# Rearranged head of an attention and expert kernel: loads over two queues, weights and late norms in later turns, products of zeros

**Profile.** One profiled execution on the slowest core, in us unless ns is written; L12 is line 12 of the kernel. 1 busy time (PEld: TensorE's weight loads), 2 busy tenths in 40 slices (PEclk: granted clock), 3 DMA queues, 4 the chain that ended last, 5 costly groups with the idle time before them and its releaser, 6 DMA issues.

```text
span 222.9 us, 4917 instructions
## 1 busy us (share of the span) xinstructions
PE 189.6 (85%) x1610; PEld 139.7 (63%) x1610; DVE 172.6 (77%) x456; ACT 146.7 (66%) x277; POOL 94.0 (42%) x177
## 2 busy tenths in 40 slices
PE   0650979899799999999999998779969989999992
PEld 0330657667567777777777784457847858787871
DVE  5559796976788989989899995237777688787781
ACT  8373315767567676776776868865947976777661
POOL 8429901895546647466475566721111000000000
PEclk9999988999999999999999999999979999999999
DMA  3387303032331331322312300100000010010011
GB/s 79 92 256 229 94 23 92 12 105 68 82 102 45 93 92 47 104 62 76 97 42 80 88 4 4 29 6 24 4 1 0 3 49 0 0 47 0 0 49 47
DMA packets 23735, 12.97 MB, mean 58 GB/s; under 512 B 4696, under 2 KB 23400, under 8 KB 23712
## 3 DMA queue, kind: packets, MB, share of 16 engines
q1 hardware_dynamic: 23616, 12.65, 20.5%
q0 software_dynamic: 96, 0.03, 0.1%
HBM read 3.86 MB, written 1.05 MB: 22 GB/s over the span
## 4 chain that ended last, share of the span: by engine, by line
PE 55%; DVE 18%; issue 10%; ACT 6%; SPq 5%; DMA 3%; POOL 2%; DVEq 0%; ACTq 0%; POOLq 0%
DVE sb_mx L754 6%; PE psum L942 6%; PE psum L903 4%; PE psum L924 3%; PE psum L860 3%; PE psum L863 3%; PE psum L861 3%; PE psum L843 3%; PE psum L844 3%; PE psum L845 3%; PE psum L852 3%; DMA sb_x<-in_x 2%; PE psum L910 2%; PE psum L900 2%; PE psum L945 2%
## 5 line engine op out<-in xcount | busy, mean ns | idle before, releaser
L754 DVE TENSOR_REDUCE sb_mx<-psum 128x2 f32<-128x512 f32 (+1 forms) x96 | 62.9, 679 | 9.7 <-PE psum L910 5.9
L565 ACT ACTIVATE sb_probs<-psum 128x512 f32<-128x512 f32 x96 | 55.6, 604 | 19.1 <-PE psum L924 18.0
L420 POOL TENSOR_SCALAR_AFFINE_SELECT sb_probs<-sb_probs 128x256 f32<-128x256 f32 (+1 forms) x96 | 45.0, 483 | 36.9 <-ACT sb_probs L565 36.3
L645 DVE TENSOR_TENSOR sb_probs<-sb_probs,psum 128x512 f32<-128x512 f32 x32 | 21.9, 684 | 11.1 <-ACT sb_probs L509 10.8
L509 ACT ACTIVATE sb_probs<-psum 128x512 f32<-128x512 f32 x36 | 21.5, 599 | 13.2 <-PE psum L845 13.1
L903 PE MATMUL psum<-sb_qk_op 96*128 96x256 bf16 x128 | 26.0, 286 | 0.0
L900 PE MATMUL psum<-sb_fut,sb_id_b 128*128 128x256 bf16 x64 | 18.4, 287 | 8.4 <-issue 6.9
L924 PE MATMUL psum<-sb_qk_op 128*128 128x256 bf16 x128 | 24.4, 272 | 0.9 <-ACT sb_probs L565 0.7
L652 DVE TENSOR_TENSOR sb_hid_l<-sb_probs,sb_hid_h 128x512 fp32r<-128x512 f32 x36 | 24.7, 686 | 0.3
L515 ACT CAST sb_hid_h<-sb_probs 128x512 fp32r<-128x512 f32 x36 | 22.2, 616 | 2.9 <-DVE sb_probs L645 2.9
L942 PE MATMUL psum<-sb_probs,sb_v_op 128*32 128x256 f32 x256 | 20.5, 391 | 0.8 <-ACT sb_o_raw L540 0.8
(11 more groups left out here) (113 smaller groups left out, 402.0 us busy)
## 6 DMA issues: line engine op xcount, KB each, us to landing
sb_qk_op<-sb_qk SPq DMA_DIRECT2D x96, 64.0 KB
sb_ctx<-in_ctx_t SPq DMA_DIRECT2D x8, 128.0 KB, 2.3
sb_num<-sb_o_raw SPq DMA_DIRECT2D x8, 128.0 KB, 2.1
out<-sb_o_raw SPq DMA_DIRECT2D x4, 256.0 KB, 2.3
sb_x<-in_x SPq DMA_DIRECT2D x3, 256.0 KB, 5.8
sb_probs<-in_rup_t SPq DMA_DIRECT2D x1, 512.0 KB, 5.8
sb_probs<-in_rdown SPq DMA_DIRECT2D x1, 512.0 KB, 6.2
sb_x<-in_x SPq DMA_DIRECT2D x2, 128.0 KB, 2.4
```

What stands on the lines that cost most here:

```text
L420: nc.gpsimd.affine_select(out=v, in_=v, compare_op=ALU.is_ge, fill=0.0, base=0, pattern=[[0, v.shape[1]], [1, P]], channel_multiplier=-1). ...
L565: nc.scalar.activation(probs[g][:, u * BANK:(u + 1) * BANK], psum[:, BANK_S + n % SB, :], ACT.Exp, scale=float(DH) ** -0.5).then_inc(s_exp, 1)
L645: nc.vector.tensor_tensor(hid[buf[k]], gel[buf[k]], psum[:, 3 + k % 2, :], ALU.mult)\
L754: nc.vector.tensor_reduce(dst, src, AX, ALU.max).then_inc(m_max, 1)
```

**Timings so far.**

| What | Before |
|---|---|
| median of 3 runs | 227.21 us (225.5 to 228.1) |
| the profiled execution: its own time, its span | 224.78 us, 222.9 us |
| mean granted TensorE clock | 0.984 of full |
| busy: TensorE, VectorE, ScalarE, GpSimd | 189.6, 172.6, 146.7, 94.0 us |
| chain that ended last | PE 55%, DVE 18%, issue 10%, ACT 6%, SPq 5%, DMA 3%, POOL 2% |

**Computes.**

```python
def layer(x, ctx):                                   # x, ctx: 8 x 256 x 128, float32
    a = layernorm(x)
    q, k, v = a @ Wq.T + bq, ctx @ Wk.T + bk, ctx @ Wv.T + bv   # 16 heads of 8
    w = softmax(causal(q @ k.T / sqrt(8)))
    x = x + (w @ v) @ Wo.T + bo
    t = layernorm(x).reshape(-1, 128)
    p = softmax(t @ router_w.T)                      # 16 experts, the 4 most probable kept, not renormalised
    gate = keep_top4(p)
    shared = sum_s(gelu(t @ shared_up[s].T) @ shared_down[s].T)          # 2 of width 64
    routed = sum_r(gate[r] * gelu(t @ routed_up[r].T) @ routed_down[r].T)  # 16 of width 64
    return x + shared + routed
```

**Patch.**

- The first loads go over two queues: x, the identity, Wq and bq and all of the rest of x on SyncE's, and Wk, bk and the contexts of batches 0 and 1 on ScalarE's. Of the first half of batch 0's operand copies, ScalarE issues three of six.
- Contexts have three buffers instead of two and are loaded a turn ahead.
- The expert weights have tiles of their own instead of lying in the probabilities' tiles. They are loaded at the start of turn 2, and split in thirds in turns 3 and 4; the gate spreader is split in turn 4.
- Of the norms of x, the third part keeps its statistics in turn 0 and is applied in unit 3 of turn 1; the fourth and fifth have statistics and application in turns 2 and 3. The residual's addition for the last tiles moves from turn 2 to turn 3, the product for the value bias from the end of turn 0 to turn 1.
- TensorE multiplies zeros: ten products of 512 columns before its first work, sixteen at the end of turn 0.
- Zero and one fills change engine and order; ScalarE's zero fills write half as many, wider elements.

```diff
+        xn_units = {(0, 9): 1, (1, 6): 2, (2, 5): 3, (3, 5): 4}
+        late_x = {2: 3, 3: 4}
+        add_bo_units = {(2, 2): 0, (2, 5): 1, (2, 8): 2, (3, 8): 3}
+        w_units = {(3, 1): ("up", 0), (3, 4): ("up", 1), (3, 7): ("up", 2), (4, 1): ("dn", 0), (4, 4): ("dn", 1), (4, 7): ("dn", 2)}
...
-            for dst, src in ((wq_sb, wq_t), (wk_sb, wk_t), (bq_sb, bq), (bk_sb, bk)):
+            for dst, src in ((wq_sb, wq_t), (bq_sb, bq)):
                 sp.dma_start(dst[:, :], src).then_inc(w_in, 16)
+            for q in range(1, len(X_PARTS)):
+                load_x(q)
...
+                    if (c, half) == (0, 0) and n % 2 == 1:
+                        continue
                     sp.dma_start(qk_op[side][pair_rows[n], heads, :, :], qk[rows, a:b + 1:b - a, :]).then_inc(op_in[half], 16)
...
-                    for q in range(2, len(X_PARTS)):
-                        load_x(q)
+                if turn.at == 2:
                     for dst, src in ((up_f[:, 0:P], sup_t), (up_f[:, P:NCH * P], rup_t), (dn_f[:, 0:E], sdown),
...
+            act.dma_start(wk_sb[:, :], wk_t).then_inc(w_in, 16)
+            act.dma_start(ctx[0][:, :], ctx_t[:, 0:S]).then_inc(ctx0_in, 16)
+            act.dma_start(bk_sb[:, :], bk).then_inc(w_in, 16)
+            act.dma_start(ctx[1][:, :], ctx_t[:, S:2 * S]).then_inc(ctx1_in, 16)
...
+            def operands_0():
+                act.wait_ge(zeros_set[0], 2)
+                act.wait_ge(qk_lo, 1)
+                for n, (a, b) in enumerate(PAIRS):
+                    if n % 2 == 1:
+                        act.dma_start(qk_op[0][pair_rows[n], 0:H // 2, :, :], qk2[0][0:P // 2, a:b + 1:b - a, :]).then_inc(op_in[0], 16)
...
+                    if t == 0 and turn.at in late_x:
+                        stats_1(late_x[turn.at])
+                    if t == 3 and turn.at in late_x:
+                        apply_1(late_x[turn.at])
+                    if (turn.at, t) == (1, 3):
+                        apply_1(2)
...
+            def warm_up(n):
+                for _ in range(n):
+                    mm(psum[:, BANK_M + 2, :], warm[:, 0:P], warm[:, :], start=True, stop=True)
...
                 if turn.at == 0:
-                    pe.wait_ge(c_in, 16 * 9)
-                    pe.wait_ge(bv_spread, 1)
-                    mm(psum[:, BANK_B, 0:E], bv_all[:, :], wo_sb[:, :], start=True, stop=True).then_inc(bv_ps, 1)
-                    pe.wait_ge(bo_done, 1)
+                    warm_up(16)
...
+            pe.wait_ge(warm_set, 1)
+            warm_up(10)
             pe.wait_ge(id_in, 16)
             pe.wait_ge(w_in, 64)
             attention(pe, turn_of)
```

More of the change, by code:

```diff
@@ L132, in xattn_moe_kernel @@
         halfs = sb("halfs", [P, NTT], F32)
-        ctx2 = [sb(f"ctx{s}", [E, S], F32) for s in range(2)]
+        ctx = [sb(f"ctx{n}", [E, S], F32) for n in range(3)]
         qk2 = [sb(f"qk{s}", [P, 6, S], BF16) for s in range(2)]
@@ L144, in xattn_moe_kernel @@
         probs = [sb(f"probs{g}", [P, J * S + J * P], F32) for g in range(G)]
-        up_f, dn_f = probs[2][:, 0:NCH * P], probs[3][:, 0:NCH * E]
+        up_f, dn_f = sb("up_f", [E, NCH * P], F32), sb("dn_f", [P, NCH * E], F32)
+        warm = sb("warm", [P, BANK], BF16)
         o_raw = sb("o_raw", [P, G, S], F32)
@@ L188, in xattn_moe_kernel @@
         x_in = [sem(f"x_in{q}") for q in range(len(X_PARTS))]
-        id_in, w_in, c_in, ff_in = sem("id_in"), sem("w_in"), sem("c_in"), sem("ff_in")
+        id_in, w_in, c_in, ff_in, warm_set = sem("id_in"), sem("w_in"), sem("c_in"), sem("ff_in"), sem("warm_set")
         zero_set, half_set, ones_set, ones_in, v_ones_set = (sem("zero_set"), sem("half_set"), sem("ones_set"),
@@ L196, in xattn_moe_kernel @@
         w_hi, w_lo, spr_set = sem("w_hi"), sem("w_lo"), sem("spr_set")
-        ctx_in, ctx1_in = sem("ctx_in"), sem("ctx1_in")
+        ctx0_in, ctx1_in, ctx_in = sem("ctx0_in"), sem("ctx1_in"), sem("ctx_in")
         qk_ps, qk_hi, qk_less = sem("qk_ps"), sem("qk_hi"), sem("qk_less")
@@ L279, in projection, with xn_bank @@
             return turn if t == unit and turn.batch(0) is not None else None
-        xn_units = {(0, 9): 1, (1, 4): 2, (1, 7): 3, (1, 10): 4}
+        xn_units = {(0, 9): 1, (1, 6): 2, (2, 5): 3, (3, 5): 4}
+        late_x = {2: 3, 3: 4}
+        add_bo_units = {(2, 2): 0, (2, 5): 1, (2, 8): 2, (3, 8): 3}
+        def xn_bank(q):
+            return BANK_PV - q % 2 if q < 3 else BANK_A
+        WTHIRD = NCH // 3 * P
+        w_units = {(3, 1): ("up", 0), (3, 4): ("up", 1), (3, 7): ("up", 2), (4, 1): ("dn", 0), (4, 4): ("dn", 1), (4, 7): ("dn", 2)}
+        w_order = {at: n + 1 for n, at in enumerate(w_units)}
         users = {
@@ L309, in load_x, with load_ctx @@
                 sp.dma_start(x2[:, tiles, :], x_v[:, tiles, :]).then_inc(x_in[q], 16)
-            def load_ctx(c, side, done):
-                start = c * S
-                sp.dma_start(ctx2[side][:, :], ctx_t[:, bass.ds(start, S)]).then_inc(done, 16)
+            def load_ctx(c):
+                sp.wait_ge(v_ps, count(c - 2))
+                sp.dma_start(ctx[c % 3][:, :], ctx_t[:, S * c:S * c + S]).then_inc(ctx_in, 16)
             load_x(0)
             sp.dma_start(id_f[:, :], ident).then_inc(id_in, 16)
-            for dst, src in ((wq_sb, wq_t), (wk_sb, wk_t), (bq_sb, bq), (bk_sb, bk)):
+            for dst, src in ((wq_sb, wq_t), (bq_sb, bq)):
                 sp.dma_start(dst[:, :], src).then_inc(w_in, 16)
+            for q in range(1, len(X_PARTS)):
+                load_x(q)
             def operands(c, side, half):
@@ L340, in turn_of @@
                 c = turn.batch(0)
-                if c is not None and not (isinstance(c, int) and c < 2):
-                    sp.wait_ge(v_ps, count(c - 1))
-                    load_ctx(c, turn.side(0), ctx_in)
                 if isinstance(c, int) and c == 0:
-                    load_ctx(0, 0, ctx_in)
-                    load_x(1)
-                    load_ctx(1, 1, ctx1_in)
                     sp.wait_ge(hrow_zero, 1)
@@ L378, in turn_of @@
                     operands(c, turn.side(0), 0)
+                    if 2 <= c + 1 < NB:
+                        load_ctx(c + 1)
                 c = turn.batch(1)
@@ L393, in _ @@
         def _(pool):
+            nc.gpsimd.memset(warm[:, :], 0.0).then_inc(warm_set, 1)
             nc.gpsimd.memset(zero[:, :], 0.0).then_inc(zero_set, 1)
@@ L396, in _ @@
             nc.gpsimd.memset(ones_b[:, :], 1.0).then_inc(ones_set, 1)
-            nc.gpsimd.memset(rden_h[:, :], 0.0).then_inc(pads_set, 1)
-            for half in range(2):
-                nc.gpsimd.memset(m_parts[half][:, :, MROWS:, :].bitcast(F32), 0.0).then_inc(pads_set, 1)
             nc.gpsimd.memset(hrow[:, :], 0.0).then_inc(hrow_zero, 1)
@@ L407, in rstd_1, with lo_part @@
                 nc.gpsimd.tensor_tensor(rs1[:, tiles], var1[:, tiles], halfs[:, tiles], ALU.pow).then_inc(rstd1, 1)
-            def lo_part(dst, full, high, n=slice(None)):
+            def lo_part(dst, full, high, n):
                 return nc.gpsimd.tensor_tensor(dst[:, n], full[:, n], high[:, n].bitcast(F32), ALU.subtract)
@@ L455, in turn_of @@
                             select(c, n)
[L456 to L460, removed]
+                    if (turn.at, t) in add_bo_units:
+                        add_bo(add_bo_units[turn.at, t])
+                    if (turn.at, t) == (0, 9):
+                        rstd_1(2)
+                    if t == 1 and turn.at in late_x:
+                        rstd_1(late_x[turn.at])
+                    if (turn.at, t) in w_units:
+                        which, n = w_units[turn.at, t]
+                        pool.wait_ge(w_hi, w_order[turn.at, t])
+                        lo_part(*((up_l, up_f, up_h) if which == "up" else (dn_l, dn_f, dn_h)), slice(WTHIRD * n, WTHIRD * (n + 1)))\
+                            .then_inc(w_lo, 1)
                     p = projection(turn, t, QK_TICK + 1)
@@ L463, in turn_of @@
                         project(p)
+                    if (turn.at, t) == (0, QK_TICK + 1):
+                        for side in range(2):
+                            nc.gpsimd.memset(v_op[side][:, :, :, :], 1.0).then_inc(v_ones_set, 1)
                     c = turn.batch(4)
@@ L476, in turn_of @@
                     nc.gpsimd.memset(g_parts[:, :, 2:, :].bitcast(F32), 0.0).then_inc(g_zero, 1)
[L477 to L481, removed]
+                    nc.gpsimd.memset(spr[:, :].bitcast(F32), 0.0).then_inc(spr_zero, 1)
             pool.wait_ge(half_set, 1)
@@ L485, in _ @@
             rstd_1(0)
-            nc.gpsimd.memset(qk_op[0][:, H // 2:H, :, :].bitcast(F32), 0.0).then_inc(zeros_set[0], 1)
+            nc.gpsimd.memset(rden_h[:, :], 0.0).then_inc(pads_set, 1)
+            for half in range(2):
+                nc.gpsimd.memset(m_parts[half][:, :, MROWS:, :].bitcast(F32), 0.0).then_inc(pads_set, 1)
             rstd_1(1)
-            nc.gpsimd.memset(spr[:, :].bitcast(F32), 0.0).then_inc(spr_zero, 1)
```

(72 more changed lines are left out.)

**Predicted.** Bound at first by a chain of loads and operand copies, then by TensorE with VectorE close behind. 227.2 - 3 - 1.5 + 1.5 = 224.2 us; predicted 223.9 us as the early gain could be larger, range 220.0 to 227.3.

**After the run.** Run time went up by 1.0%.

The changed kernel takes 227.13 us (median of 19 runs, 224.45 to 228.85), the kernel before 224.71 us (median of 19 runs, of which three stand in the table of before). The ratio is 1.0104, with a 95% interval of 1.0071 to 1.0137: 1% slower. Some executions of a kernel come out slower as a whole; medians here are over all of its runs and ratios over the others alone, so the two can differ by about half a per cent. The profiled execution took 227.41 us, with a span of 225.6 us and a mean granted clock of 0.953 (before: 224.78, 222.9 and 0.984).

A forecast was written before the change was run, and what follows sets the result against it.

The forecast's parts named there:

- The early gain: Start of the kernel: turn 1 begins 3 us earlier, at about 20 us, and takes 11.3 us instead of 12.8.
- What is given back: Turns 2 to 4: late norms overflowing VectorE in turns 2 and 3, plus weight work and loads, cost 1.5 us in all.
- The normalisation's length: VectorE in turns 2 and 3: normalising four tiles of x takes 2.49 us, less where GpSimd is quieter.
- The other side: Slow zeros until 23.3 us, turn 2 stalled behind weights, VectorE overfilled in turns 2 and 3: 230 us; slower 0.09.
- The weights: Weight work on ScalarE and GpSimd in turns 3 and 4, loads ahead of turn 2's operands: within the 1.5 us charged.

**Why the prediction was wrong.**

The forecast was 1.5% faster (227.2 to 223.9 us); the change is 1.04% slower by the ratio (224.71 to 227.13 us by the medians). The main cause: the normalisations of late x, moved into turns 2 and 3. With them alone put back the kernel took 222.67 us, 4.5 us less than the changed one (4.2 by the ratios to the kernel before) and 0.85% less than the kernel before. That 227.13 us lies just under the upper end of the forecast range, 227.3, is luck: the sum started from 227.2 us, the median of three runs, where 19 runs of the kernel before gave 224.71.

- **The early gain: about right in sum, wrong in its parts.** Forecast were 3 us at the start of turn 1 and 1.5 us within it, 4.5 together. Turn 1 started 0.96 us earlier (22.84 to 21.88 us), since the zeros, begun at 16.98 us, ended only at 22; but it took 8.4 us instead of 12.8, and turn 2 started 5.4 us earlier. The zeros were no part of this gain: without any of them turn 2 started 1.13 us earlier still, and the kernel took 224.36 us (ratio 1.0024 to the kernel before).
- **What is given back: this step failed.** The prediction set VectorE's 10.27 busy us against a stretch of 12.20, added the norms, let each turn overflow by half of at most 1.4 us, and charged 1.5 us in all. Measured were 3.17 us in turn 2, 3.51 in turn 3 and 0.66 in turn 4, 7.3 in all. The stretch wasn't a turn, which lasted 13.65 and 14.96 us, but that error made the load look worse, not better: in turn 2 VectorE had 3.2 us to spare (10.42 busy of 13.65) and got 3.67 more to do, 0.4 us too much, and in turn 3 its 14.95 busy us would still have fitted into 14.96. What failed is the budget itself. VectorE's program has the four tiles at one place. They are a block of 2.5 to 2.9 us behind which the reductions and the split of the maxima stand (the next reduction began at 38.93 us, right behind the block of 36.48), and TensorE stood for 2.31 and 2.04 us before the transposes of that block. Time to spare that is spread over a turn didn't take up such a block: even with the clock kept full the norms cost 1.35 us in turn 2 and 2.20 in turn 3. That the same work in smaller pieces would fit is argued from this and not shown, as no run split the block.
- **The low clock: left out.** After each of the two waits the granted clock fell to half for about 3.5 us. With products of zeros in the two waits the clock stayed full, the transposes started as late, and the kernel took 224.17 us (ratio 1.0022), with turn 7 reached 2.44 us earlier. The Trainium skill, "TensorE: Matmul & The Clock Gate", section "HAM oscillation — how this bites in real kernels", says that a wait of the engine can bring its clock down for the products after it; the filled waits agree.
- **The normalisation's length: the long value was the right one.** The prediction took 2.49 us by the row, less where GpSimd is quieter. It took 1.11 us in turn 1 with GpSimd idle, and 2.52 and 2.88 us in turns 2 and 3 beside GpSimd's additions, low parts and masks. The Trainium skill, "SBUF — State Buffer", section "Who interferes with whom", has a tensor-by-scalar operation of VectorE in its fast mode and a GpSimd instruction exclude each other; the lengths agree with that. No run took all of GpSimd's work away; with the weights' low part alone gone from beside it, the block in turn 3 took 2.12 us instead of 2.88.
- **The other side: right in part.** It named products of zeros until 23.3 us, overfilled turns 2 and 3 and a stall for operands behind the weights, at 230 us; 9% was given to any slower outcome. The zeros ended at 22.0 us. The turns were long, though by the block and not by the sum of the work. The stall was there too but lay beside it: with the transposes moved from unit 5 to unit 8, TensorE stood 2.50 us for those copies in turn 2 instead, and the kernel took 229.81 us.
- **The weights: charged with almost nothing.** Two halves of 1.4 us leave 0.1 of the 1.5 us for them. Their splits lengthened turn 4 by 0.7 us, and turn 3 by 0.6 where the norms were out of the way (15.24 us, and 14.62 with the weights moved). Their loads cost turn 2 nothing there (14.23 and 14.30 us). Loading and splitting them two turns later moves the cost: the kernel stayed at 226.21 us (ratio 1.0129 to the kernel before, 1.0035 to 1.0223).

Up to turn 7, taken at the moment at which ScalarE reads the projection there, the change won 4.80 us and lost 7.34. Of the loss, 5.8 us are the norms': so much shorter are turns 2 to 4 with the norms put back. 2.3 us of that are the low clock behind the two waits (the 1.24 and 1.03 us by which turns 2 and 3 were shorter with the waits filled), and 3.5 the blocks and waits. The other 1.5 us stay with the norms put back: 0.7 in turn 4, where the splits are, 0.3 in turn 3, and 0.6 in turn 2, whose cause was not isolated. The norms' absence from turn 1 had won 0.9 to 2.2 us of the 4.80 (turn 2's reading came at 34.42 and 35.76 us in the two kernels with the norms put back, against 33.53).

**What to carry to other kernels.**

Work moved from an idle prologue into a full pipeline is priced by the block that it makes in its engine's order and by who stands behind it, not by the engine's busy share. Putting the block's consumer three units later did not help here, since the next waits, for a copy and for the reductions behind the block, were as long; so look for the wait behind the one that the profile names. Splitting the block is the untried remedy. Look also at what runs beside the new place: the same normalisation took 1.11 us in the one and 2.5 to 2.9 in the other. Then ask what a wait of 2 us of TensorE does to the clock after it.

**What the runs showed of the hardware.**

- Waits of 2.31 and 2.04 us of TensorE were each followed by some 3.5 us at half the clock (a product of 512 columns 0.63 instead of 0.38 us); with 2.55 us of products of zeros in their place the clock stayed at 1.00. It isn't certain at each wait: with the weights two turns later turn 2's wait of the same length was followed by the full clock and the turn took 15.58 us, the same as with the wait filled.
- Both kernels' profiled executions had one more low stretch near 165 us, as had one of the six experiments'. From the reading in turn 7 to the end the two took 112.2 and 112.35 us, the kernels with the waits filled and without zeros 110.7. Whether the change makes it likelier wasn't tested; it can be part of the 2.8 us (1.8 by the ratios) by which the kernel without zeros was below the changed one, of which 1.44 us lie before turn 7's reading.
- The clock's column isn't proof of a fast clock at the start: in the kernel before and in the one without zeros it reads 1.00 up to 30 us, while the first products of turn 1 (from 22.84 and 19.08 us) run at half the rate: two of them 0.63 us, against 0.38 us later.
